# Graph attention with residual and layer norm: the order of VectorE's work on the last two tiles

## The edit

In the last pair, `add_residual` and `normalise` of a tile directly follow its `take_out`, so that all of the even tile's work stands ahead of the odd tile's `take_out`. At the later steps both calls are left out for that pair. Other pairs are as before.

```diff
             def dve_step(s):
                 p, j = divmod(s - LAG_N, STEPS)
+                last = p == PAIRS - 1
                 if s >= LAG_N and j in (0, 1):
                     take_out(p, j)
+                    if last:
+                        add_residual(p, j)
+                        normalise(p, j)
                 if known(s - LAG_F):
                     fill_scores(s - LAG_F)
                     minimum(s - LAG_F)
@@
-                if s >= LAG_N and j in (2, 3):
+                if s >= LAG_N and j in (2, 3) and not last:
                     add_residual(p, j - 2)
-                if s >= LAG_N and j in (3, 4):
+                if s >= LAG_N and j in (3, 4) and not last:
                     normalise(p, j - 3)
```

## The computation

```python
q, k, v = x @ W_q.T + b_q, x @ W_k.T + b_k, x @ W_v.T + b_v
z = (q @ k.T) / sqrt(512) * adj
z = where(z == 0.0, -10000.0, z)
h = relu(softmax(z, axis=1) @ v)
s = x + h
out = (s - mean(s)) / sqrt(var(s) + 1e-5)      # mean and variance of a row
```

## Baseline

| | |
|---|---|
| median of 3 runs | 1031.02 us (1030.33 to 1032.44) |
| the profiled execution's own time | 1032.18 us |
| its span in the trace | 1030.0 us |
| granted TensorE clock, mean | 0.998 |
| TensorE busy | 1014.5 us (98% of the span) |
| VectorE busy | 749.2 us (73%) |
| ScalarE busy | 439.1 us (43%) |
| GpSimd busy | 52.9 us (5%) |
| chain that ended last, share of TensorE | 94% |

### One profiled run, no edit

One profiled execution on the slowest core, in us unless ns is written; L12 is line 12 of the kernel. 1 busy time (PEld: TensorE's weight loads), 2 busy tenths in 40 slices (PEclk: granted clock), 3 DMA queues, 4 the chain that ended last, 5 costly groups with the idle time before them and its releaser, 6 DMA issues.

```text
span 1030.0 us, 15066 instructions
## 1 busy us (share of the span) xinstructions
PE 1014.5 (98%) x5420; PEld 531.4 (52%) x5420; DVE 749.2 (73%) x1344; ACT 439.1 (43%) x934; POOL 52.9 (5%) x49
## 2 busy tenths in 40 slices
PE   8999999999999999999999999999999999999996
PEld 4444445446455464554644645546455464554653
DVE  6884626887686866968778677687686866968774
ACT  4653554454344334443354433435344344443361
POOL 0005700000000000000000000000000000000000
PEclk9999999999999999999999999999999999999999
DMA  8971124565466475664655646557475575654664
GB/s 282 200 166 38 75 89 123 132 150 128 123 164 133 107 171 132 149 143 108 169 134 133 158 103 166 141 112 168 121 164 133 108 169 133 152 121 105 139 138 93
DMA packets 289782, 140.96 MB, mean 137 GB/s; under 512 B 249143, under 2 KB 252470, under 8 KB 289709
## 3 DMA queue, kind: packets, MB, share of 16 engines
q1 hardware_dynamic: 287072, 135.26, 55.4%
q10 hardware_dynamic: 2636, 4.75, 1.5%
HBM read 67.08 MB, written 12.58 MB: 77 GB/s over the span
## 4 chain that ended last, share of the span: by engine, by line
PE 94%; DMA 3%; DVE 1%; SPq 1%; issue 0%; ACT 0%; POOL 0%; POOLq 0%; ACTq 0%; DVEq 0%
PE bank L910 18%; PE bank L912 18%; PE bank L911 18%; PE bank L1025 13%; PE bank L1027 13%; PE bank L1026 13%; DMA pT<-stage 1%; DMA xT<-stage 1%; DMA T<-in_x_dram 1%; DVE stage L780 0%; SPq L356 0%; ACT stage L493 0%; SPq L353 0%; DVE row_stats L847 0%; DVE y L844 0%
## 5 line engine op out<-in xcount | busy, mean ns | idle before, releaser
L910 PE MATMUL bank<-xT,G 128*128 128x512 f16 (+1 forms) x728 | 265.1, 364 | 0.7 <-ACT probs L584 0.7
L912 PE MATMUL bank<-xT,G 128*128 128x512 f16 (+1 forms) x728 | 265.1, 364 | 0.0
L911 PE MATMUL bank<-xT,G 128*128 128x512 f16 (+1 forms) x728 | 265.1, 364 | 0.0
L758 DVE SCALAR_TENSOR_TENSOR probs<-bank,r_all,adj_ring 128x512 f32<-128x512 f32 (+1 forms) x182 | 129.5, 711 | 151.7 <-PE bank L912 150.7
L1025 PE MATMUL bank<-V,pT 128*128 128x512 f16 (+1 forms) x676 | 234.3, 347 | 0.3 <-DMA pT<-stage 0.3
L1027 PE MATMUL bank<-V,pT 128*128 128x512 f16 (+1 forms) x676 | 234.3, 347 | 0.0
L1026 PE MATMUL bank<-V,pT 128*128 128x512 f16 (+1 forms) x676 | 234.3, 347 | 0.0
L493 ACT ACTIVATE adj_ring<-adj_ring 128x512 f32<-128x512 f32 (+1 forms) x182 | 107.2, 590 | 184.7 <-DMA adj_ring<-in_adj_dram 184.6
L493 ACT ACTIVATE stage<-probs 128x512 f16<-128x512 f32 (+1 forms) x136 | 80.1, 589 | 133.5 <-DMA pT<-stage 131.1
L762 DVE SCALAR_TENSOR_TENSOR probs<-probs 128x512 f32<-128x512 f32 (+1 forms) x182 | 119.0, 654 | 6.3
L768 DVE TENSOR_REDUCE mins<-probs 128x1 f32<-128x512 f32 (+1 forms) x182 | 117.9, 648 | 6.2
(11 more groups left out here) (119 smaller groups left out, 989.8 us busy)
## 6 DMA issues: line engine op xcount, KB each, us to landing
adj_ring<-in_adj_dram SPq DMA_DIRECT2D x150, 256.0 KB, 2.8
x_in<-in_x_dram SPq DMA_DIRECT2D x27, 256.0 KB, 2.8
out_dram<-y SPq DMA_DIRECT2D x25, 256.0 KB, 2.4
G<-g_kept SPq DMA_DIRECT2D x11, 512.0 KB, 3.8
g_kept<-probs SPq DMA_DIRECT2D x5, 1024.0 KB, 4.3
pT<-stage SPq DMA_TRANSPOSE x221, 2.8
adj_ring<-in_adj_dram SPq DMA_DIRECT2D x25, 127.5 KB, 2.8
T<-in_x_dram ACTq DMA_DIRECT2D x8, 256.0 KB, 3.0
```

What stands on the lines that cost most here:

```text
L758: nc.vector.scalar_tensor_tensor(out=u, in0=score_bank[SCORE_BANK[s % STEPS]][:, 0:width[b]], scalar=r_all[:, t:t + 1], in1=adj_t[s % RING ...
L910: nc.tensor.matmul(dst, lhs[0], rhs[0], start=(j == 0), stop=False)
L911: nc.tensor.matmul(dst, lhs[0], rhs[1], start=False, stop=False)
L912: return nc.tensor.matmul(dst, lhs[1], rhs[0], start=False, stop=(j == n - 1))
```

## On the chip

Run time stayed within half a per cent, down by 0.19%.

The kernel took 1029.14 us (median of 18 runs, 1028.2 to 1031.49), the kernel before 1031.28 us (18 runs, 1030.14 to 1033.11). The ratio is 0.9981, with a 95% interval of [0.9974, 0.9988], which is a gain of 1.2 to 2.7 us. The profiled execution took 1028.87 us.

A forecast was written before the change was run, and what follows sets the result against it. The prediction took TensorE to bound the kernel nearly to its end, with the change acting in the tail behind it. A tail gain of 1.35 to 1.5 us, perhaps less a tenth or two, gave 1029.6 us, range 1028.7 to 1030.9.

The forecast's parts named there:

- The place of the gain: Last pair's tail on VectorE: 1.75 us of even work leaves the gap between odd take-out and odd residual, leaving 0.79 us.
- The odd take-out 0.1 to 0.3 us later: Last pair on VectorE: odd take-out, behind the even normalise, starts at 1021.5 to 1021.7 in place of 1021.40.
- The odd power as before: GpSimd's power in the last odd chain: residual to normalise stays 2.73 us, as in the kernel before.
- The sum: Odd take-out to last normalise's end: 0.79 + 2.73 + 0.55 = 4.07 us, ending 1025.6 to 1025.75, not 1027.10; gain 1.35 to 1.5.
- The early store may give back a tenth or two: Kernel's end: stores' landing stays 2.4 us; the even store going about 4 us ahead may give back a tenth or two.
- The time and the chances: Whole kernel: 1029.6 us; chances faster by over 0.2% 0.14, within 0.2% 0.83, slower by over 0.2% 0.03.
- The likeliest case, within 0.2%: Whole kernel: a small gain, 0.14% of the time, that stays within 0.2%; chance 0.83.
- The way to the other side: Last pair: VectorE waits on an even power 2 us longer than any seen; odd chain starts at 1023.6, time 1031.6 us.

## Looking back

### Why the prediction was right, but for the power

The main cause: in the last pair VectorE stood idle for 3.13 us before the odd tile's output was there, and then did the even tile's residual and statistics ahead of the odd tile's. The change puts that work into the idle time. From the start of TensorE's last matmul to the end of the last normalise it is 4.24 us in place of 6.11, and the last store, 2.9 us, follows as before. The runs gained 1.2 to 2.7 us (ratio 0.9981, interval [0.9974, 0.9988]), which holds the 1.87 us of the tail.

- *The place of the gain.* The prediction took 1.75 us of even work out from between the odd take-out (VectorE's read of the odd tile's finished product) and the odd residual, less a handoff of 0.12. That interval went from 2.42 to 0.79 us: right. With the even residual addition alone moved ahead, the tail was 5.38 us; with the old order in the changed file it was 6.10. The size of the gain follows what is moved.
- *The odd take-out 0.1 to 0.3 us later.* The prediction had the odd take-out wait for the even normalise ahead of it. This step failed, as no delay came: the take-out starts 0.42 us after the last matmul's start, beside 0.41. The step had charged the even power at 0.78 to 0.95 us; it took 0.55. Even so the margin is small: the even normalise ended 0.06 us before the odd take-out began.
- *The odd power as before.* This is the term that was mis-sized: variance to normalise was carried over at 1.06 us and measured 0.81. The row that the prediction read had all 26 powers at 547, 780 and 955 ns (least, median, most), and it took the longer ones as the power's own length. What makes them long is VectorE's work beside them. In the kernel before, the even normalise ran beside each of the 13 odd powers, and all 13 took 0.78 or 0.79 us. The change took it away from the last one, which took 0.55. With the even normalise alone put back beside this power, it took 0.78 us again and the tail 4.47 us.
- *The sum.* Forecast was a gain of 1.35 to 1.5 us; the tail gave 1.87. The odd power (0.25 us) and the delay of the take-out that didn't come (0.1 to 0.3) are the difference; both are the same mis-sized term, the power.
- *The early store may give back a tenth or two.* From the last normalise to the end of the span it is 2.89 us, beside 2.90: nothing. With the even normalise back in its place the even store left 1 us ahead of the odd one, as before, and the kernel still took 1029.25 us.
- *The time and the chances.* 1029.6 us was forecast, in 1028.7 to 1030.9; measured were 1029.14. A part of this closeness is luck: the forecast started from 1031.02 us, the median of 3 runs, and 18 runs of the same kernel gave 1031.28, so a start that was 0.26 us low made up for a part of a gain that was put too small. The likeliest case, within 0.2%, holds by the ratio (0.19%), but the interval reaches to both sides of 0.2%, so it came in by a narrow margin.
- *The scatter.* An execution scatters by more than the gain: in the five profiles TensorE's last matmul started between 1019.03 and 1020.99 us, and at 1019.66 with the old order in the changed file. Whoever compares the two spans alone reads a gain of 3.3 us. Of the 1.42 us of it that lie ahead of the tail, 0.94 were there long before the last pair. For the other 0.48, a wait of TensorE for a transposed tile, it isn't shown that they are chance: both profiles with the old order have the wait, the three with even work ahead don't. The interval would hold them beside the tail (2.35 us) as well as it holds the tail alone.
- *The way to the other side.* A power 2 us longer than any seen, with VectorE waiting on it before the odd output, didn't occur: the wait was 0.67 us and ended before TensorE was done.

### What to carry to other kernels

At the end of a kernel, look for an engine that idles for the last result and then does work on an earlier one: that work belongs into the idle time, and its worth is its length on the chain behind the last result. Count the tail from an event that both kernels share, since single spans scatter by more than such a gain. Before an operation's median goes into a sum, ask why its shortest and longest differ; here it was what ran beside it, and the change altered that too.

### What the runs showed of the hardware

GpSimd's power on 128x1 elements takes 0.55 us when VectorE is idle beside it, as in both powers of the last pair of the changed kernel. Where VectorE runs the residual addition, which reads two tiles of SBUF, or the normalise beside it, the power ends 0.40 to 0.41 us after that instruction. In the kernel before, the 0.95 us power ended at 1024.92, 0.41 after the odd residual addition (1023.82 + 0.69); the 0.78 us power ended at 1026.51, 0.40 after the even normalise (1025.57 + 0.54). With the even normalise put back behind the odd statistics, the power ended at 1024.61, 0.41 after that normalise. The only other power of the kernel before that took over 0.8 us, at 0.93, also stands beside an instruction that reads two tiles of SBUF (L780). In the middle of the kernel before, the power beside an instruction that reads a PSUM bank and one full tile of SBUF keeps its 0.55 us though VectorE is busy all along; the timeline of before shows it:

```profile
350.01 0.75 DVE L758 SCALAR_TENSOR_TENSOR probs<-bank,r_all,adj_ring 128x512 f32<-128x512 f32 x1
350.12 0.55 POOL L486 TENSOR_TENSOR rstd<-var_eps,minus_half 128x1 f32<-128x1 f32 x1 [59.69 <-DVE var_eps L851]
```

The Trainium skill has a rule for this, in "SBUF — State Buffer", section "Who interferes with whom": a VectorE instruction with two SBUF inputs, or in a mode that takes both port pairs, such as `tensor_scalar` can, excludes a GpSimd instruction that reads SBUF for its whole length, and whichever issues first keeps the ports. The traces agree: each VectorE instruction that held the power up had started 0.15 to 0.17 us before the power's record, and the one with a single full tile of SBUF as input did not hold it up. That the normalise, which reads one tile, ran in such a mode is not shown; the runs show only that it held the power up. The Trainium skill, "Perfetto Trace Analysis", section "GPSIMD Engine Instruction", warns against taking GpSimd's recorded spans as they are; here the start-to-start interval on VectorE, variance to normalise, differs by 0.25 us (1.06 and 0.81) and so bears out the 0.23 us between the records.
